# Spreading GpSimd's scatters over its other work and over TensorE's products

### Which function is being tuned?

```python
def attn(x):                       # x already through _layernorm
    xn = (x - mu) * rsqrt(var + eps) * gamma + beta
    q, k, v = xn @ Wq + bq, xn @ Wk + bk, xn @ Wv + bv     # 8 heads; v is 128 wide in each
    p = softmax(q @ k.T / sqrt(16))
    return (p @ v).reshape(S, B, D, H).sum(-1).reshape(B, S, D)

def ffn(x):                        # u = x through _layernorm, as 8192 rows
    gates = sigmoid(u @ centroids.T)                       # top 2 of 8 kept, made to sum to 1
    h = gelu(u @ W1[e] + b1[e])                            # 128 -> 512 for each expert e
    outs = h @ W2[e] + b2[e]                               # 512 -> 128
    return sum over e of gates[e] * outs[e]

x = x + attn(_layernorm(x))
x = x + ffn(_layernorm(x))
```

### What does the change do?

In attention the set of four scatters is cut into four calls: the first where the set stood, one behind the `att_n` operation, one behind the addition to `X1`, and one behind the `rstd2` operation, ahead of `shift2`. (In even periods, which have no `rstd2`, the last two follow each other.) In the expert stage the second, third and fourth scatter of a tile each wait for one more of TensorE's hidden products of the next step; the last tiles have no such wait. Where attention overlaps the first tiles, scatters wait for such products too. The additions on `tick` are gone, and GpSimd waits directly.

```diff
-                    wait(pool, slots_known, n + 1)
-                    if t.batch(3):
-                        wait(pool, av_done, 2 * t.batch(3)[0] + 2)
-                    wait(pool, ticked, 2 * n + k)
-                    pool.tensor_tensor(tick[1][:], tick[0][:], tick[0][:], ALU.add).then_inc(ticked, 1)
-                    for c in range(4):
+                nb = t.batch(3)
+                step = 4 * t.i + t.r - 35 if t.fixed else -1
+
+                def scatter(first, last):
+                    if not pr:
+                        return
+                    n, par_s = pr
+                    if first == 0:
+                        known = n + 1 if t.fixed else pool.to_reg(n + 1)
+                        groups = 0 if not nb else 2 * nb[0] + 2 if t.fixed else pool.to_reg(2 * nb[0] + 2)
+                        pool.wait_ge(const_ready, 3)
+                        pool.wait_ge(slots_known, known)
+                        if nb:
+                            pool.wait_ge(av_done, groups)
+                        if step >= 2:
+                            pool.wait_ge(h_psum, 4 * step)
+                    for c in range(first, last):
+                        if c == 2 and step >= 1:
+                            pool.wait_ge(h_psum, 4 * step + 1)
                         pool.indirect_dma_start(slots, bass.IndirectOffsetOnAxis(slot_idx[par_s][:, k, c:c + 1], 0),
                                                 y_row[par_s][k][:, c, :], None).then_inc(scattered[par_s][k], 16)
-                nb = t.batch(3)
+
+                scatter(0, 1)
                 if nb:
...
                     wait(pool, rden_ready, b + 1)
                     pool.tensor_tensor(att_n[par][:], att[par][:, :, :, 0:DK],
...
+                scatter(1, 2)
+                if nb:
                     wait(pool, att_n_ready, b + 1)
                     xs = X1[:, bass.ds(b * 2, 2), :]
                     pool.tensor_tensor(xs, xs, att_n[par][:].rearrange("p g m d -> p g (m d)"),
                                        ALU.add).then_inc(x1_ready, 1)
+                scatter(2, 3)
                 if ln2:
...
                     pool.tensor_tensor(rstd2[:], var2[:], minus_half[:], ALU.pow).then_inc(rstd2_ready, 1)
+                scatter(3, 4)
+                if ln2:
                     wait(pool, rstd2_ready, ln2[0] + 1)
                     pool.tensor_tensor(shift2[:], neg_mean2[:], rstd2[:], ALU.mult).then_inc(shift2_ready, 1)
...
-                    pool.wait_ge(res_ready, n + 1)
-                    pool.wait_ge(gate_row_ready, n + 1)
-
-                    if since(n, 1):
-                        pool.wait_ge(added_ticked, n)
-                    pool.tensor_tensor(tick[2][:], tick[0][:], tick[0][:], ALU.add).then_inc(added_ticked, 1)
+                    done_tiles = n + 1 if t.fixed else pool.to_reg(n + 1)
+                    pool.wait_ge(const_ready, 3)
+                    pool.wait_ge(res_ready, done_tiles)
+                    pool.wait_ge(gate_row_ready, done_tiles)
+
                     for c in range(SLOTS // P):
+                        if t.early and c % 2 == 0:
+                            pool.wait_ge(h_psum, 4 * (n + 2) + 2 + c // 2)
+                        if not t.early and c > 0 and not (t.fixed and n + 3 >= FFN_TILES):
+                            products = 4 * (n + 3) + c if t.fixed else pool.to_reg(4 * (n + 3) + c)
+                            pool.wait_ge(const_ready, 3)
+                            pool.wait_ge(h_psum, products)
                         pool.indirect_dma_start(
```

More of the change, by code:

```diff
@@ L159, in build @@
         b_cur = [sb(f"b_cur{n}", [P, FC + 1]) for n in range(4)]
-        tick = [sb(f"tick{n}", [P, 1]) for n in range(3)]
         gate_row = [sb(f"gate_row{n}", [P, SLOTS // P, 2]) for n in range(4)]
@@ L220, in build @@
         added = [sem(f"added{n}") for n in range(4)]
-        ticked, added_ticked = sem("ticked"), sem("added_ticked")
         gate_row_ready = sem("gate_row_ready")
@@ L426, in body @@
                 if t.fixed and t.i == 1 and t.r == 0:
-                    sp.wait_ge(route_const, 7)
+                    sp.wait_ge(route_const, 6)
                     sp.dma_start(slots.rearrange("(c p) w -> p c w", p=P)[:, E * REGION // P:, :], pad_rows[:]).then_inc(padded, 16)
@@ L546, in set_v_and_route @@
                 pool.memset(pad_rows[:], 0.0).then_inc(route_const, 1)
-                pool.memset(tick[0][:], 0.0).then_inc(route_const, 1)
-                pool.wait_ge(route_const, 5)
+                pool.wait_ge(route_const, 4)
                 pool.affine_select(out=before[:], in_=ones_bf[:], compare_op=ALU.is_gt, fill=0.0, base=0,
@@ L579, in body @@
                 k, pr = (0, t.pair(-9)) if t.odd else (1, t.pair(-10))
-                if pr:
-                    n, par_s = pr
-                    wait(pool, slots_known, n + 1)
-                    if t.batch(3):
-                        wait(pool, av_done, 2 * t.batch(3)[0] + 2)
-                    wait(pool, ticked, 2 * n + k)
-                    pool.tensor_tensor(tick[1][:], tick[0][:], tick[0][:], ALU.add).then_inc(ticked, 1)
-                    for c in range(4):
+                nb = t.batch(3)
[3 more added lines that the diff above has]
+                        return
+                    n, par_s = pr
+                    if first == 0:
[10 more added lines that the diff above has]
+                            pool.wait_ge(h_psum, 4 * step + 1)
                         pool.indirect_dma_start(slots, bass.IndirectOffsetOnAxis(slot_idx[par_s][:, k, c:c + 1], 0),
                                                 y_row[par_s][k][:, c, :], None).then_inc(scattered[par_s][k], 16)
-                nb = t.batch(3)
+                scatter(0, 1)
                 if nb:
@@ L875, in body @@
                         if t.fixed and rank_n[0] == 0:
-                            pe.wait_ge(route_const, 7)
+                            pe.wait_ge(route_const, 6)
                         wait(pe, picked_ready, rank_n[0] + 1)
```

### What does the profiler show before the change?

The page is one execution under the profiler, slowest core; times in us unless marked ns, Lnnn a source line. Parts: engine busy times, 40 slices in busy tenths (PEclk is TensorE's granted clock), DMA queues, the critical chain, the costliest instruction groups (busy, mean ns, idle before and its releaser), DMA issues.

```text
span 694.4 us, 14387 instructions
## 1 busy us (share of the span) xinstructions
PE 579.6 (83%) x3889; PEld 439.0 (63%) x3889; DVE 533.8 (77%) x1588; ACT 468.7 (68%) x872; POOL 457.0 (66%) x539
## 2 busy tenths in 40 slices
PE   3699999999899999899868889779999999999200
PEld 1476666666666667666546767567888888888100
DVE  5888999999999999989844688456777777777273
ACT  3346787777777777776549877567888888888000
POOL 5313436878787877877684677875777878888700
PEclk9979999999999999999888899999999999999655
DMA  4725556455456545455156467998887777776099
GB/s 129 185 65 161 146 149 169 138 159 145 139 163 175 161 145 158 113 152 159 52 152 195 144 202 207 259 236 232 243 254 234 228 244 240 232 244 194 8 404 320
DMA packets 107569, 127.31 MB, mean 183 GB/s; under 512 B 19949, under 2 KB 86009, under 8 KB 106496
## 3 DMA queue, kind: packets, MB, share of 16 engines
q1 hardware_dynamic: 89600, 105.34, 52.4%
q0 software_dynamic: 9088, 16.94, 7.4%
q10 hardware_dynamic: 8832, 4.46, 2.2%
HBM read 69.26 MB, written 33.72 MB: 148 GB/s over the span
## 4 chain that ended last, share of the span: by engine, by line
PE 29%; DMA 7%; DVE 4%; ACT 3%; issue 3%; SPq 2%; POOL 2%; POOLq 0%; DVEq 0%; ACTq 0%
PE ps_max L945 4%; PE ps_max L947 4%; PE ps_max L946 4%; DMA probs<-comb 3%; PE ps_route L996 2%; DMA probs<-slots 2%; PE ps_st L945 2%; PE ps_proj L1004 2%; PE ps_st L946 2%; PE ps_st L947 2%; POOL comb L649 1%; DMA slots<-pad_rows 1%; PE ps_mv L945 1%; PE ps_mv L946 1%; PE ps_mv L947 1%
## 5 line engine op out<-in xcount | busy, mean ns | idle before, releaser
L649 POOL DMA_INDIRECT comb<-probs,gate_row x156 | 179.4, 1150 | 42.7 <-issue 38.8
L674 ACT ACTIVATE probs<-ps_st 128x512 f32<-128x512 f32 x256 | 147.6, 593 | 73.7 <-PE ps_st L825 72.3
L1035 DVE TENSOR_REDUCE row_max<-ps_max 128x2 f32<-128x512 f32 x256 | 173.2, 684 | 24.1 <-PE ps_max L813 20.0
L1302 DVE TENSOR_TENSOR k_stack<-probs,k_stack 128x512 fp32r<-128x512 f32 x156 | 108.0, 692 | 72.4 <-ACT k_stack L771 70.6
L813 PE MATMUL ps_max<-k_stack,q_stack 96*128 96x256 f32 x512 | 132.6, 344 | 25.3 <-DVE row_max L1035 24.2
L588 POOL DMA_INDIRECT slots<-y_row,slot_idx x128 | 126.1, 985 | 41.8 <-issue 40.9
L813 PEld LDWEIGHTS ps_max<-k_stack,q_stack 96*128 96x128 f32 x512 | 81.7, 198 | 75.8 <-DVE row_max L1035 50.2
L825 PE MATMUL ps_st<-q_stack,k_stack 128*128 128x256 f32 x512 | 105.2, 289 | 1.5 <-ACT probs L674 1.3
L825 PEld LDWEIGHTS ps_st<-q_stack,k_stack 128*128 128x128 f32 x512 | 80.3, 193 | 5.7 <-ACT probs L674 3.9
L843 PE MATMUL ps_av<-probs,v_aug 128*32 128x256 f32 x1024 | 71.2, 397 | 0.3 <-issue 0.3
L768 ACT ACTIVATE probs<-ps_st,b_cur 128x512 f32<-128x512 f32 x78 | 54.0, 692 | 22.8 <-DMA b_cur<-b_all 17.2
(11 more groups left out here) (176 smaller groups left out, 1232.8 us busy)
## 6 DMA issues: line engine op xcount, KB each, us to landing
q_stack<-w_split SPq DMA_DIRECT2D x78, 512.0 KB, 4.9
probs<-slots SPq DMA_DIRECT2D x39, 260.0 KB
q_stack<-q_hi SPq DMA_DIRECT2D x64, 128.0 KB, 2.7
k_stack<-k_hi SPq DMA_DIRECT2D x64, 128.0 KB, 3.1
probs<-comb SPq DMA_DIRECT2D x8, 1024.0 KB, 7.9
X<-in_L_attn_x_dram SPq DMA_DIRECT2D x16, 256.0 KB, 3.7
q_stack<-q_lo SPq DMA_DIRECT2D x32, 128.0 KB, 3.0
k_stack<-k_lo SPq DMA_DIRECT2D x32, 128.0 KB, 3.2
```

The source lines that it names most:

```text
L649: pool.indirect_dma_start(comb_rows, bass.IndirectOffsetOnAxis(gate_row[r][:, c, 1:2].bitcast(I32), 0), res[r][:, c * P:(c + 1) * P], None ...
L674: act.activation(probs[slot % 2][:, h, :, :], ps_st[h % 2][:], ACT.Exp, scale=DK ** -0.5).then_inc(exp_done, 1)
L1035: dve.tensor_reduce(row_max[slot % 2][:, sc, 2 * hp:2 * hp + 2], ps_max[k % 2][:], AX.X, ALU.max).then_inc(smax_reduced, 1)
L1302: dve.tensor_tensor(lo, x, hi.bitcast(F32), ALU.subtract).then_inc(s, 1)
```

### How long did it take before?

| what | value |
|---|---|
| median of 3 runs | 694.26 us (692.89 to 697.55) |
| the profiled execution's own time | 696.14 us |
| span of its profile | 694.4 us |
| TensorE busy (matmul) | 579.6 us (83%) |
| VectorE busy | 533.8 us (77%) |
| ScalarE busy | 468.7 us (68%) |
| GpSimd busy | 457.0 us (66%) |
| scatters to `comb` (L649) | 156, 179.4 us, 1150 ns each |
| scatters to `slots` (L588) | 128, 126.1 us, 985 ns each |
| additions on `tick` (L586, L647) | 32 and 39, 7.2 and 10.1 us |

### Did it help?

New time over old: 1.0686, so slower.

The changed kernel takes 743.58 us (median of 10 runs, 737.51 to 747.47) against 695.41 us before: a ratio of 1.0686, interval 1.0649 to 1.0723. It is slower by 48 us, above the range of the prediction (690 to 718 us).

The account below looks back on a forecast made before the run. The prediction took TensorE and VectorE together to set attention's pace, with GpSimd nearly full. From 694 us it added 13 for late `shift2` and took off 2 for the expert stage: 705 us, 690 to 718 for 8 in 10.

Parts of the forecast that it names:

- that `shift2` comes later, and nearly by how much: Attention's odd periods: three scatters among GpSimd's four operations make `shift2` about 2.2 us later, perhaps 2.0.
- the step from `shift2` straight to `y_row`: Attention's odd periods: ScalarE waits for `shift2`, then normalises `y_row` ahead of its next exponentials; `shift2` about 2.0 to 2.2 us later.
- that half of the delay is absorbed: Attention: after slack and run-ahead half the `shift2` delay, 1.0 us, reaches TensorE in each of thirteen odd periods: +13 us.
- the 2 us back from the expert stage: Expert stage, 440 to 520 us: less bursty scatters give back 2 of the 8.6 us that TensorE misses.

### Why was the prediction right about the direction and wrong about the size?

**The main cause.** The odd period's last scatter lands too late. Attention runs in periods of one batch, and in an odd one GpSimd issues the four scatters of a pair's rows for the first expert. ScalarE writes each pair's normalised rows into one of two buffers, and for the first expert's rows it must wait until the scatters of the odd period just before have read that buffer. Before, the four scatters were issued back to back and had landed by the time `shift2` was there, so ScalarE waited 9.0 us in all, for `shift2`. Spread, the last scatter goes out just ahead of `shift2` and lands about 2 us behind the end of its issue, and ScalarE waits 54.8 us in all, in 14 places, for the landing. With the four scatters put back as one set in odd periods alone the kernel took 704.14 us, in all periods 695.18, against 743.58 us as changed and 695.41 before.

**Right: that `shift2` comes later, and nearly by how much.** The forecast was that three scatters among GpSimd's four operations from `att_n` to `shift2` make `shift2` about 2.0 to 2.2 us later. The trace shows 1.8 us (6.44 us behind the end of `rden`, the reciprocal by VectorE that `att_n` needs, in place of 4.66).

**Wrong: the step from `shift2` straight to `y_row`.** The forecast let `y_row` start when `shift2` is there. It left out the second condition in the same place of the code, the landing of the scatters, and so the scatters themselves were counted only as time of GpSimd. That the time came out on the forecast's side is in part luck: the wait that it named was not the one that held ScalarE. In the odd period shown `y_row` started 8.18 us behind the end of `rden`, against 4.89 before (222.37 - 217.48): 3.3 us later, not 2. By these rows the late `shift2` alone would have made it about 1.8 us later, and the landing adds the other 1.5 (an estimate; no run has a late `shift2` without a late landing). Two runs separate the conditions. With the three later scatters all directly behind `att_n`, `shift2` came as late as in the changed kernel (6.43 us), the last scatter went out earlier, and the time fell from 743.58 to 718.06 us. With all three behind `shift2`, `shift2` came earlier than it ever did (2.91 us), and the time rose to 751.27 us.

The Trainium skill, Perfetto Trace Analysis, section Per-engine timelines, says that the profiler ends a GpSimd DMA when its descriptors are written, not when the data have moved. The trace agrees: the interval ended at 188.79, and what waited for the landing went on at 190.78. The Trainium skill, DMA: Bandwidth & Descriptors, section on the anatomy of one DMA from GpSimd, gives about 2.0 us of fixed cost per DMA, most of it the receipt of the write; here 1.99 us (changed kernel), 1.94 us (three scatters behind `shift2`) and 2.69 us (three behind `att_n`) passed between the end of the last issue and the start of what waited, and 2.9 to 3.7 us from its start. Read so, the 1 us intervals of the scatters in the profile are only about the first third of what the waiting engine sees.

**Wrong: that half of the delay is absorbed.** The forecast let 1.0 of 2.0 us reach TensorE in each of 13 pairs. Five pairs of the steady stretch took 222.37 - 119.14 = 103.23 us before and 237.78 - 120.91 = 116.87 us after, by the starts of `y_row`:

```profile
119.14 0.88 ACT L703 ACTIVATE y_row<-X,shift,rstd 128x128 f32<-128x128 f32 x2 [0.59 <-POOL shift L608]
```

```profile
120.91 0.88 ACT L722 ACTIVATE y_row<-X,shift,rstd 128x128 f32<-128x128 f32 x2 [4.65 <-DMA slots<-y_row,slot_idx]
...
237.78 0.88 ACT L722 ACTIVATE y_row<-X,shift,rstd 128x128 f32 x2 [3.30 <-DMA slots<-y_row,slot_idx]
```

That is 2.7 us more for each pair, of 3.3 us of delay in the one looked at: some four fifths pass on. ScalarE's exponentials behind `y_row` come late, TensorE's score products wait for them (from 120 to 340 us the trace puts 14.6 us of TensorE's idle time down to them, 0.2 before), and the next pair's `rden` is late as well, so the buffers only shift the wait. From the `y_row` ahead of the first such wait to the one behind the last, 384.45 - 97.92 = 286.53 us became 424.28 - 95.12 = 329.16:

```profile
97.92 0.87 ACT L703 ACTIVATE y_row<-X,shift,rstd 128x128 f32<-128x128 f32 x2
...
384.45 1.65 ACT L703 ACTIVATE y_row<-X,shift,rstd 128x128 f32<-128x128 f32 x4 [0.47 <-POOL shift L608]
```

```profile
95.12 0.87 ACT L722 ACTIVATE y_row<-X,shift,rstd 128x128 f32<-128x128 f32 x2
...
424.28 1.65 ACT L722 ACTIVATE y_row<-X,shift,rstd 128x128 f32<-128x128 f32 x4 [4.00 <-DMA slots<-y_row,slot_idx]
```

So 14 waits cost 42.6 us, 3.0 each, two of them in the overlap with the first tiles; the forecast had 13 of 1.0.

Part of this may be TensorE's clock. Its granted clock was 1.00 in all five pairs before. After, it was 0.93 in three of the five, which took 23.4 to 23.6 us each, and 1.00 in two, which took 23.0 and 23.2 us; before, the five took 19.8 to 21.2 us. So some 2 us more for each pair are there at the full clock too; the lower clock may hold part of the rest, and the runs don't separate the two.

**Wrong, and small: the 2 us back from the expert stage.** The forecast had TensorE get back 2 of the 8.6 us that it misses from 440 to 520 us, with the tiles' scatters spaced by its products. With attention's scatters as before and that spacing kept, it misses 7.8 us in the same stretch, and the kernel's time is the same (ratio 1.0012, 0.9981 to 1.0044).

**A rival that falls as the main cause.** VectorE is busy 21 us longer in the changed kernel (555.0 us against 533.8), which could have been the cause. But with the three later scatters behind `att_n` it is busy 543.2 us and with them behind `shift2` 542.6 us, and these two kernels lie 33 us apart (718.06 and 751.27 us). It may well be the 9 us that stay when only the even periods are spread (704.14 against 695.18 us), and some part of the changed kernel's loss; that was not isolated.

### What carries over to other kernels?

A DMA issued by an engine has two ends: when the engine is free, and when the buffer is. Before moving one later in its engine's order, look up who waits for its semaphore, and add the landing (here 2 to 2.7 us behind the end of the issue) to the place where it will stand. A set that is issued early, while its engine would have waited for something else anyway, is already nearly free. Spread transfers only if their burst costs something that the trace shows; here spreading them gave back nothing that could be measured in the kernel's time.

### What was not expected of the hardware?

Small VectorE operations on two SBUF operands can be held by GpSimd's elementwise work. `neg_mean` (128x4), 177 ns on average before, took 859 ns after, where a weight split of GpSimd (`bv_raw<-Wv_raw,ones_e`) now falls on it. Before, and then after:

```profile
L1172 DVE TENSOR_TENSOR neg_mean<-mv,minus_one 128x4 f32<-128x4 f32 x16 | 2.8, 177 | 0.6
```

```profile
188.52 1.54 DVE L1191 TENSOR_TENSOR neg_mean<-mv,minus_one 128x4 f32<-128x4 f32 x1
188.83 0.21 POOL L622 TENSOR_TENSOR shift<-neg_mean,rstd 128x4 f32<-128x4 f32 x1
188.98 1.05 POOL L561 TENSOR_TENSOR bv_raw<-Wv_raw,ones_e 128x512 fp32r<-128x512 f32 x1
```

It ends at 190.06, as GpSimd's operation does (190.03). It began 0.46 us ahead of that operation, when GpSimd was on its last scatter and then on `shift2`; what held it in this first part isn't shown. The Trainium skill, SBUF — State Buffer, section SBUF: two separate sides, says that the two engines share a pair of ports as an exclusive lock, also for a VectorE operation with two SBUF inputs against GpSimd's reads; the 1.54 us of the row above and its end with GpSimd's operation fit this. The reductions of `row_max`, which read PSUM, show none of it: 684 ns on average before, 683 after.
